# Router logits taken from the layer 1 attention map instead of from the normalised rows

### What is the reference?

```python
h = _layernorm(x) * (1 + ca) + sa                      # layer 1
x = x + ga * _L1_attn_ref(h, ...)
h = _layernorm(x) * (1 + cb) + sb
x = x + gb * _L1_ffn_ref(h, ...)
# in _L1_ffn_ref, E = 8 experts, K = 2:
logits = x @ router_w.T
probs = jax.nn.softmax(logits, axis=-1)
rw, sel = jax.lax.top_k(probs, K)
cw = zeros.at[token, sel].set(rw)
y = einsum('etf,efd->etd', silu(x @ w_gate) * (x @ w_up), w_down)   # per expert
shared = silu(x @ sw_gate) * (x @ sw_up) @ sw_down
out = einsum('te,etd->td', cw, y) + sigmoid(x @ gate_w.T) * shared
```

### What was edited?

The router's weights, scaled by 1 + cb, are centred: the mean over the width is taken off, so that the mean of X drops out of the product. They are multiplied by the map (MC, transposed first), which gives 9 columns MCX beside the 9 centred ones. With Z3T, 16 matmuls of 18 columns give both the share of the attention and that of the rows before it. VectorE multiplies the latter by the earlier deviation SD3, adds the former, multiplies by the new reciprocal deviation and adds the constant CB. The deviations now come from ScalarE's square root and VectorE's reciprocal. The normalised rows and their transposes are still made, for the experts and the shared expert, with the transposes of the last two groups behind the ranks; group 2 is normalised on GpSimd. The shared products come after the ranks, and the numbers of clock-holding matmuls (`FILL`) change. Renamed semaphores and declarations are cut from the diff.

```diff
@@ -28,7 +28,7 @@
 MAGIC = 1.5 * 2.0 ** 23
 SHIFT = 0.25
 UNIT = 1.0 / (D * SHIFT)
-FILL = (20, 4, 0, 0)
+FILL = (10, 16, 16)
 WARM = 5
 ...
@@ -232,9 +240,8 @@
-        NORMA, NORMD = (4, 4, 0, 2), (0, 0, 4, 2)
-        Z4A = [sum(NORMA[:g + 1]) for g in range(4)]
-        Z4D = [sum(NORMD[:g + 1]) for g in range(4)]
+        Z4A = (4, 8, 8, 12)
+        Z4P = (0, 0, 4, 4)
         @blk.sync
         def _(sp):
 ...
@@ -259,7 +266,7 @@
             sp.dma_start(WD1[:, NE, :, :], swd1).then_inc(s_we, 16)
             zv = z_dram.ap().rearrange("(t p) d -> p t d", p=128)
             sp.wait_ge(S("z4a"), Z4A[3])
-            sp.wait_ge(S("z4d"), Z4D[3])
+            sp.wait_ge(S("z4p"), Z4P[3])
             sp.wait_ge(S("weights"), 2)
             for g in range(4):
                 sp.dma_start(zv[:, 4 * g:4 * g + 4, :], Z3[:, 4 * g:4 * g + 4, :]).then_inc(S("z_rows"), 16)
 ...
@@ -298,9 +305,10 @@
             return (2, 5)[j] if p == 1 else j
-        OUT = (1, 5, 6, 0)
-        UB = (5, 3, 7, 5) + (7,) * 4
-        LB = (4, 7)
+        OUT = (1, 5, 6, 2)
+        UB = (5, 7, 3, 5) + (7,) * 4
+        NK = NE + 1
+        GRAM, VALUES, KEYS, OUTS, MAP, MAP_T = 0, 1, 3, 5, 7, 8
         def heads(ap):
 ...
@@ -448,6 +456,12 @@
                 if a is not None:
                     mid_tvT(a, 0)
                     mid_tvT(a, 1)
+                if i == 0:
+                    act.wait_ge(s_we, 96)
+                    act.wait_ge(S("one_c"), 2)
+                    nc.scalar.activation(RW[:, 0:NK], RT[:, :], ACT.Identity, scale=ONEC[:, 1, 1:2]).then_inc(S("rw"), 1)
+                    nc.scalar.activation(RW[:, NK:2 * NK], RT[:, :], ACT.Identity, scale=MOD[:, 1, 3:4])\
+                        .then_inc(S("rw"), 1)
                 if m is not None:
                     back_z2(m)
                     back_h2T(m)
 ...
@@ -455,6 +469,8 @@
                     front_hT(n)
+            act.wait_ge(S("constants_set"), 3)
+            nc.scalar.activation(TBS[:, 0:1], EPST[:, :], ACT.Sqrt)
             for g in range(4):
                 act.wait_ge(S("z3T_ps"), g + 1)
                 nc.scalar.activation(Z3T[:, 512 * g:512 * g + 512], B[6 + g % 2][:, :], ACT.Copy)\
 ...
@@ -463,28 +479,50 @@
 ...
+            act.wait_ge(S("l1_ps"), MAP_T + 1)
+            nc.scalar.activation(MCT[:, :], B[3][:, 128:256], ACT.Copy).then_inc(S("mcT"), 1)
+            act.wait_ge(S("l1_ps"), MAP_T + 2)
+            nc.scalar.activation(MCX[:, 0:NK], B[3][:, 256:256 + NK], ACT.Copy).then_inc(S("mcT"), 1)
+
+            def deviation(g):
+
+                ts = slice(4 * g, 4 * g + 4)
+                act.wait_ge(S("mv4"), 4 * g + 4)
+                nc.scalar.activation(SD4[:, ts], MV[:, 3, ts, 1], ACT.Sqrt, bias=EPST[:, :]).then_inc(S("sd4"), 1)
+
+            def norm4(g, a, b):
+                act.wait_ge(S("nm4"), g + 1)
+                for t in range(4 * g + a, 4 * g + b):
+                    nc.scalar.activation(Z4[:, t, :], X[:, t, :], ACT.Identity, bias=NM[:, t:t + 1],
+                                         scale=RS[:, 3, t:t + 1]).then_inc(S("z4a"), 1)
+
+            def h4T(g):
+                act.wait_ge(S("h4T_ps"), g + 1)
+                nc.scalar.activation(H4T[:, 512 * g:512 * g + 512], B[(0, 3)[g % 2]][:, :], ACT.Identity,
+                                     bias=MOD[:, 1, 3:4], scale=ONEC[:, 1, 1:2]).then_inc(S("h4T"), 1)
+
+            deviation(0)
+            deviation(1)
+            norm4(0, 0, 4)
+            deviation(2)
+            norm4(1, 0, 2)
+            deviation(3)
+            nc.scalar.activation(TBS[:, 1:2], EPST[:, :], ACT.Exp)
+            norm4(1, 2, 4)
+            norm4(3, 0, 4)
+            h4T(0)
             def shared_silu(n):
                 act.wait_ge(S("sgu_ps"), n + 1)
 ...
@@ -494,11 +532,13 @@
                 if n < 2:
                     nc.scalar.activation(US[n % 2], B[UB[n]][:, :], ACT.Copy).then_inc(S("u_sb"), 1)
-            shared_silu(0)
             act.wait_ge(S("rt_sub"), 2)
             nc.scalar.activation(PX[:, :, :], PR[:, :, :], ACT.Exp).then_inc(S("rt_exp"), 1)
             nc.scalar.activation(WK[1], WK[1], ACT.Exp).then_inc(S("rt_exp"), 1)
             nc.scalar.activation(GATE[:, :], LG[:, :, NE], ACT.Exp, scale=-1.0).then_inc(S("rt_exp"), 1)
+            for g in range(1, 4):
+                h4T(g)
+            shared_silu(0)
             shared_silu(1)
             shared_silu(2)
 ...
@@ -684,8 +724,9 @@
                 pe.wait_ge(S("wd0_ok"), 1)
                 pe.wait_ge(S("diag"), 3)
-                mm(B[7][:, 0:384], ones, DG[:, :, :].rearrange("p k d -> p (k d)"), start=True, stop=True)\
-                    .then_inc(S("rowb_ps"), 1)
+                mm(B[7][:, 0:384], ones, DG[:, :, :].rearrange("p k d -> p (k d)"), start=True, stop=True)
+                pe.wait_ge(S("rw"), 2)
+                mm(B[7][:, 384:384 + 2 * NK], ones, RW[:, :], start=True, stop=True).then_inc(S("rowb_ps"), 1)
             def z3T(g):
                 if g >= 2:
 ...
@@ -813,26 +854,35 @@
                               MC[:, :], start=True, stop=True)
                 last.then_inc(S("o_ps"), 1)
+            def router_weights(k):
+
+                if k == 0:
+                    mm(B[3][:, 128:256], MC[:, :], ident, start=True, stop=True, is_transpose=True)\
+                        .then_inc(S("l1_ps"), 1)
+                else:
+                    pe.wait_ge(S("mcT"), 1)
+                    pe.wait_ge(S("centred"), 2)
+                    mm(B[3][:, 256:256 + NK], MCT[:, :], MCX[:, NK:2 * NK], start=True, stop=True)\
+                        .then_inc(S("l1_ps"), 1)
+
+            def logits():
+
+                pe.wait_ge(S("mcT"), 2)
+                for t in range(T):
+                    last = mm(B[4][:, 2 * NK * t:2 * NK * t + 2 * NK], Z3T[:, 128 * t:128 * t + 128], MCX[:, :],
+                              start=True, stop=True)
+                last.then_inc(S("lg_ps"), 1)
+
             def h4T(g):
                 if g >= 2:
                     pe.wait_ge(S("h4T"), g - 1)
                 pe.wait_ge(S("z4a"), Z4A[g])
-                if Z4D[g]:
-                    pe.wait_ge(S("z4d"), Z4D[g])
+                if Z4P[g]:
+                    pe.wait_ge(S("z4p"), Z4P[g])
                 for t in range(4 * g, 4 * g + 4):
-                    last = mm(B[2 + g % 2][:, 128 * (t % 4):128 * (t % 4) + 128], Z4[:, t, :], ident,
+                    last = mm(B[(0, 3)[g % 2]][:, 128 * (t % 4):128 * (t % 4) + 128], Z4[:, t, :], ident,
                               start=True, stop=True, is_transpose=True)
                 last.then_inc(S("h4T_ps"), 1)
-
-            def logits(g):
-                if g == 2:
-                    pe.wait_ge(S("h4T_d"), 1)
-                else:
-                    pe.wait_ge(S("h4T"), min(g + 1, 3))
-                for t in range(4 * g, 4 * g + 4):
-                    last = mm(B[LB[g // 2]][:, 9 * t:9 * t + 9], H4T[:, 128 * t:128 * t + 128], RT[:, :],
-                              start=True, stop=True)
-                last.then_inc(S("lg_ps"), 1)
             def shared_gu(n, halves=(0, 1)):
 ...
@@ -840,6 +890,7 @@
                 g, f = n // 2, n % 2
                 cols = slice(512 * g, 512 * g + 512)
                 if 0 in halves:
+                    pe.wait_ge(S("h4T"), g + 1)
                     if n == 0:
                         pe.wait_ge(S("x3"), 3)
                     else:
 ...
@@ -847,7 +898,7 @@
                     mm(B[6][:, :], SGU[:, 128 * f:128 * f + 128], H4T[:, cols], start=True, stop=True)
                 if 1 in halves:
                     if n == 2:
-                        pe.wait_ge(S("picked"), 2)
+                        pe.wait_ge(S("h4T"), 4)
                     if n == 3:
                         pe.wait_ge(S("u_sb"), 1)
                     if n >= 4:
 ...
@@ -868,18 +919,23 @@
             pe.wait_ge(s_we, 96)
             pe.wait_ge(S("wd1_scaled"), NE + 1)
-            for g in range(4):
-                attend(g)
-            for g in range(5):
-                if g < 4:
-                    h4T(g)
-                if g >= 1:
-                    logits(g - 1)
-                if g < 4:
-                    stay_warm(FILL[g], 1)
+            attend(0)
+            router_weights(0)
+            attend(1)
+            router_weights(1)
+            attend(2)
+            attend(3)
+            logits()
+            pe.wait_ge(S("x3"), 1)
+            stay_warm(FILL[0], 1)
+            h4T(0)
+            stay_warm(FILL[1], 1)
+            h4T(1)
+            stay_warm(FILL[2], 1)
             def ranks():
                 pe.wait_ge(S("picked"), 2)
+                pe.wait_ge(S("x3"), 4)
                 M = MH[:, :, :].rearrange("p t e -> p (t e)")
                 for n in range(T + 1):
                     if n == 0:
 ...
@@ -904,10 +960,11 @@
                               start=(n % T == 0), stop=(n % T == T - 1))
                 last.then_inc(S("idx_ps"), 1)
```

(102 more changed lines are left out.)

1 line of the change is left out of this document (removed).

### What did one profiled run look like?

The page is one execution under the profiler, slowest core; times in us unless marked ns, Lnnn a source line. Parts: engine busy times, 40 slices in busy tenths (PEclk is TensorE's granted clock), DMA queues, the critical chain, the costliest instruction groups (busy, mean ns, idle before and its releaser), DMA issues.

```text
span 303.0 us, 4645 instructions
## 1 busy us (share of the span) xinstructions
PE 240.9 (79%) x1335; PEld 178.0 (59%) x1335; DVE 179.5 (59%) x563; ACT 116.4 (38%) x253; POOL 184.7 (61%) x281
## 2 busy tenths in 40 slices
PE   8838579979979999898769857899979897967400
PEld 3427468768778887596769326457546465443200
DVE  2373569984986886512561698476646663634505
ACT  1241247665674843334062470533333332332000
POOL 2468553998897883550180173777777777777530
PEclk9875989998997999999965797999999997999855
DMA  6997000000000000000000070222122122122177
GB/s 197 371 381 327 3 0 1 3 0 0 2 1 0 3 0 0 2 0 0 2 2 2 0 141 16 50 58 53 51 47 56 52 55 53 53 47 59 44 209 206
DMA packets 17144, 19.33 MB, mean 64 GB/s; under 512 B 2560, under 2 KB 14464, under 8 KB 16864
## 3 DMA queue, kind: packets, MB, share of 16 engines
q1 hardware_dynamic: 13904, 12.89, 13.5%
q0 software_dynamic: 2496, 5.16, 6.9%
q10 hardware_dynamic: 720, 0.98, 0.9%
HBM read 14.36 MB, written 4.67 MB: 63 GB/s over the span
## 4 chain that ended last, share of the span: by engine, by line
PE 39%; DVE 8%; DMA 8%; POOL 6%; issue 5%; ACT 2%; SPq 2%; POOLq 0%; DVEq 0%
PE bank L930 6%; PE bank L948 5%; DMA WM<-z_rows,GI 4%; PE bank L864 3%; PE bank L645 3%; PE bank L632 3%; POOL WM L1571 2%; PE bank L847 2%; DMA y_rows<-W,DI 2%; PE bank L833 2%; DVE P L1308 2%; PE bank L604 2%; PE bank L855 2%; DMA W1s<-y_rows 2%; SPq L272 2%
## 5 line engine op out<-in xcount | busy, mean ns | idle before, releaser
L1571 POOL DMA_INDIRECT WM<-z_rows,GI x39 | 37.9, 971 | 16.0 <-issue 7.3
L1579 POOL DMA_INDIRECT y_rows<-W,DI x39 | 38.4, 986 | 13.3 <-issue 8.2
L930 PE MATMUL bank<-WGU,W 128*128 x78 | 40.8, 607 | 0.0
L1362 DVE TENSOR_SCALAR W<-bank,WROW 128x128 f32<-128x128 f32 x39 | 13.7, 351 | 32.3 <-PE bank L948 22.4
L527 ACT ACTIVATE W<-bank 128x256 f32<-128x256 f32 x39 | 15.0, 383 | 44.1 <-PE bank L930 44.1
L948 PE MATMUL bank<-WD1g,A 128*128 x156 | 26.8, 295 | 2.1 <-DVE A L1355 2.1
L948 PEld LDWEIGHTS bank<-WD1g,A 128*128 128x128 f32 x156 | 20.9, 195 | 10.5 <-issue 9.2
L632 PE MATMUL bank<-H2T,WGU 128*128 128x256 f32 x96 | 24.4, 380 | 0.0
L922 PEld LDWEIGHTS bank<-CF,WM 128*128 128x128 f32 x39 | 5.5, 142 | 31.1 <-DMA WM<-z_rows,GI 25.9
L520 ACT ACTIVATE W<-bank,MOD,ONEC 128x128 f32<-128x128 f32 x39 | 17.7, 454 | 9.9 <-PE bank L922 9.9
L1417 POOL TENSOR_TENSOR RS<-VE,minus_half 128x2 f32<-128x2 f32 (+1 forms) x24 | 19.8, 825 | 2.0
(11 more groups left out here) (209 smaller groups left out, 551.4 us busy)
## 6 DMA issues: line engine op xcount, KB each, us to landing
WGU<-wgu_dram SPq DMA_DIRECT2D x1, 2048.0 KB, 10.5
W1s<-y_rows SPq DMA_DIRECT2D x6, 256.0 KB, 5.2
z_rows<-Z SPq DMA_DIRECT2D x4, 260.0 KB, 4.9
X<-x_in_dram SPq DMA_DIRECT2D x4, 256.0 KB, 8.7
WD<-wd_dram SPq DMA_DIRECT2D x1, 1024.0 KB, 11.3
out_dram<-X SPq DMA_DIRECT2D x4, 256.0 KB, 2.6
WM<-wmod_dram ACTq DMA_DIRECT2D x2, 384.0 KB, 7.0
WM<-z_rows,GI POOLq DMA_INDIRECT x39, 2.6
```

What stands on the lines that cost most here:

```text
L930: mm(B[2 + j % 2][:, :], XT[j % 3], w[:, bass.ds(e * (2 * FE), 2 * FE)], start=True, stop=True)\
L1571: G.indirect_dma_start(GX[j % GATHERS], None, z_dram.ap(), bass.IndirectOffsetOnAxis(GI[:, j:j + 1].bitcast(U32), 0))\
L1579: G.indirect_dma_start(y_dram.ap(), bass.IndirectOffsetOnAxis(DI[:, j:j + 1].bitcast(U32), 0), YX[j % SCATTERS], None).then_inc(S(f"scatte ...
```

### How fast was the old version?

| | |
|---|---|
| time, median of three runs | 302.46 us |
| the profiled execution's own time | 304.81 us |
| its span | 303.0 us |
| TensorE matmul busy | 240.9 us (79%) |
| VectorE busy | 179.5 us (59%) |
| ScalarE busy | 116.4 us (38%) |
| GpSimd busy | 184.7 us (61%) |
| mean granted clock | 0.893 |
| share of the chain that ended last: PE, DVE, DMA, POOL | 39%, 8%, 8%, 6% |

### Faster or slower?

Run time went down by 3.5%.

The changed kernel takes 291.65 us, the median of four runs (291.14 to 294.09), against 302.91 us (300.72 to 304.14, four runs). The ratio is 0.9652 with a 95% interval of 0.9572 to 0.9732. The profiled execution took 291.14 us with a span of 289.3 us, at a mean granted clock of 0.938 (0.893 before).

What follows compares the result with a forecast made beforehand. One serial path from the layer 1 map to the first expert was taken as the bound. Ranks 10 us earlier, less losses behind them, left 7 us (last places matmuls 185.0 to 177.8): 295.8 us, between 291.5 and 299.8.

Steps and rivals of the forecast that it cites:

- Taking the logits from the map starts picking 10.3 us earlier: Layer 1 router: logit matmuls run beside the attention, so picking starts near 156.5 instead of 166.85 us.
- The preparation in layer 0 costs nothing: Router's preparation in layer 0: some small operations in a stage with waits, counted as nothing.
- Three of the ten microseconds are lost behind the ranks: Ranks to last places matmuls: transposes and shared products moved behind the ranks cut the 10 us gain to 7.
- the last places matmuls: End of the routing path before the experts: forecast to end near 177.8 us, against 185.0 before.
- GpSimd's token one-hots: Behind the ranks: 3.98 us of GpSimd work, standing behind two shared products; the moved work was estimated to end near 176.5.
- The low clock as the danger: Shared products: low clock leaves about 4 us gain; lasting into first experts, with one-hots waiting, 304 us; slower chance 0.04.
- The root: VectorE ahead of picking: three small reciprocal pairs added, costing some 1.4 us.

### Why was the prediction right, and where its sizes were off?

**The main cause.** Before, picking the experts waited for deviations, normalising, transposes, evacuations and logits, and started 20.66 us after the layer 1 map. With the logits taken from the map it starts 9.26 us after it, straight behind the statistics, and the indices for the gathers are copied 28.44 us after the map in place of 38.86. These 10.4 us are the greater part of the 13.7 us between the two traced executions; the median went from 302.91 to 291.65 us. Making VectorE wait 3.3 us ahead of picking in the changed kernel brought the copy 4.2 us later and the median to 294.84 us, 3.2 us above that of the changed kernel in an earlier series of runs, so this is the path that sets the end.

**What the 10.4 us are made of.** With the clock held at 1.00 in the kernel before, by small matmuls in TensorE's idle gap, 4.8 us came back with no other edit (38.86 to 34.07 us, median 298.62 against 303.32). The long chain was dear partly because it ran on TensorE just after a gap that let the clock fall to 0.50, the 1.2 GHz level, for 16 us. TensorE: Matmul & The Clock Gate in the Trainium skill says in its part 1 that "the default state is throttled, and activity releases the throttle"; the traces agree, with 0.50 after the gap (0.35 us busy of 4) and 1.00 where the gap was filled. A gap is not all of it: in the changed kernel with picking held the clock was at 0.61 in 4 us of which TensorE was busy for 3.70, behind 4 us in which it never rested. The other 5.4 to 5.6 us stay with the clock held, and with the clock held and the root added as well (33.83 us). Up to 1.25 us of them are the added matmuls, which stand in that chain themselves; 4.1 us or more are the dependence, with the order of work that its removal allows, and no run separates the two. The kernel before had such matmuls in its chain too:

```profile
155.35 2.13 PE bank L703 x20
...
159.85 0.44 PE bank L703 x4
```

The rows for the transposes behind the first of these were ready at 156.28 us (ScalarE normalised them from 154.63 on, in 1.65 us), so up to 1.6 us of the old chain may have been the holding of a clock that it did not hold. No run takes them out.

**How large the gain is depends on the execution it is set against.** The 4.8 us were read against an execution that had lost its clock (304.81 us, mean clock 0.893). In one series of runs the kernel before took 296.50 and 299.08 us in its two executions with the higher mean clock (0.929 and 0.918), and the same kernel with the clock held 296.28 to 298.80 us: no difference that can be seen. Against the mean of those two the changed kernel without its clock-holding matmuls, at 290.96 us, gained 6.8 us. In another series 11 of 19 executions of the kernel before had a median of 296.38 us at 0.924 or more, 4.7 us above the 291.65 of the changed kernel. So the change is worth 11.3 us against executions of 300.72 to 304.14 us, and some 5 to 7 us, by these two estimates, against its executions at the higher mean clock. That those kept the clock in this stage is likely but was not traced.

**Taking the logits from the map starts picking 10.3 us earlier: the right mechanism, and a little more.** It was 11.4 us counted from the map (20.66 to 9.26), with the four added operations on the logits then inside picking. From its first operation to the use of the ranks it took 5.61 us, where the prediction had about 6.2 us. The ranks came 11.74 us earlier, not 10.

**The preparation in layer 0 costs nothing: not contradicted.** The map came at 144.38 us, and at 142.54 to 146.19 us in the other traces, of kernels with and without the preparation; a cost of some tenths can't be seen in that.

**Three of the ten microseconds are lost behind the ranks: mis-sized.** This is the step that failed. From the use of the ranks to the index copy it was 12.25 us before and 13.57 after, so 1.3 us were lost, not 3. The mechanism was right, only less of it: shared products and GpSimd's and ScalarE's work did move behind the ranks, and the last places matmuls now wait for ScalarE. But the prediction let GpSimd's token one-hots end at 176.5 us, 30.3 after the map; they ended at 171.64, 27.3 after it. The chain of waits of the changed kernel shows the queue that did form (start us, us, what):

```profile
160.69 0.78 ACT Z3T L513
161.47 0.02 issue
161.48 1.28 ACT L531
162.77 0.01 issue
162.78 0.61 ACT QKV L531
163.38 0.14 issue
163.52 1.10 PE bank L898 x2
164.62 0.87 PE bank L906 x2
...
168.84 2.34 ACT P L548 x8
171.18 0.02 issue
171.20 1.07 ACT P L551
172.27 0.05 issue
172.32 0.48 PE bank L959 x8
```

ScalarE's evacuation, its table load, three shared silus with a pair of shared products between each two, and its own one-hots follow each other. In the section What ACT_TABLE_LOAD costs of ScalarE: Activation LUTs, the Trainium skill gives about 1283 ns for the load, which the 1.28 us here meets, and a drain of about 1380 ns beside it, which this row does not show: the next activation starts at 162.78, 1.30 us after the load began.

**The low clock as the danger: it did not come as priced.** The prediction priced a low clock through the shared products at 3 us of the gain and built its way to a slower kernel on it. In the traced execution of the changed kernel the clock stayed at 1.00 from the map to the copy. Where it fell to 0.50 across the ranks, with the clock-holding matmuls taken out, the index copy came only 0.8 us later and the median was 290.96 us. In two other variants it was also low just behind the ranks: with picking held (0.75 and 0.83 in two windows of 4 us) the way from the ranks to the copy was 0.8 us longer than in the changed kernel, and with the power put back (0.74 in one window) 1.3 us. A low clock through all the shared products occurred in no trace. That the clock's return in the old stage would itself be about half of the gain was in none of the prediction's terms; the time was contained, unnamed, in the early start of picking.

**The root: priced as a cost, and needed.** The prediction had it as 1.4 us more on VectorE. It was 0.7: the last statistics started 8.97 us after the map, against 8.24 before. In the kernel before it alone changed nothing (38.80 us against 38.86 from map to index copy, median 302.60 against 303.32). But with the power put back into the changed kernel VectorE waited 3.09 us for the last factor, and the copy came 3.5 us later, with a median of 294.69 us (of a later series). The gains of the parts don't add up, since each shows only where the one before it has left the path.

**The number held narrowly, and in part by luck.** The 291.65 us lie 0.15 us above the lower end of the stated 291.5 to 299.8 us. The forecast named no dependence of the old time on how much of the stage ran at the low clock, and the kernel before, with no edit, took from 294.87 to 299.08 us at the higher mean clocks and up to 305.08 us at the lower ones; against its executions of 296.50 and 299.08 us the same kernel would have gained some 5 us less than against those of the first measurement.

The median fell by 11.3 us, where 6.7 were forecast; the prediction's own terms (185.0 to 177.8 us for the last places matmuls) give 7.2. Of the difference of 4.6 us, 1.6 come from the earlier ranks (11.7 against 10.1) and 1.6 from the smaller loss behind them (1.3 against 2.9). For the rest the executions of the kernel before lie too far apart to say.

### What carries over to other kernels?

When a decision (routing, sorting, picking) waits for a long chain of data preparation, ask whether it can be computed from the operands of an earlier linear step; the rest of the preparation then goes where engines idle. Read first how much of such a chain is TensorE at its low clock after a gap. Filling the gap is a one-line test: here it returned nearly half of the 10.4 us against the execution that had lost the clock, and nothing against executions of the same kernel with a higher mean clock. And judge a part of a change within the whole of it: the root was worth nothing alone and about 3 us in company.

### What did the runs show of the hardware?

VectorE's half-precision one-hots take very different times. Three instructions of the same shape in the changed kernel, and in the one without its clock-holding matmuls (each line: min/median/max in ns, first and last start):

```profile
L1383 DVE TENSOR_TENSOR P<-CH,ROW x3: 1219/2285/2285, 163.5 to 166.8; 128x1024 f16<-128x1024 f16 x3
```

```profile
L1383 DVE TENSOR_TENSOR P<-CH,ROW x3: 1212/1217/2292, 162.9 to 166.3; 128x1024 f16<-128x1024 f16 x3
```

They take about 1.2 us or about 2.3 us, and which of the two goes with what GpSimd was doing when they started. In the changed kernel the first started at 163.5 us, ahead of GpSimd's product (164.01 to 165.81), and took 1.22 us though that product began while it ran. The second and third started at 164.6 and 166.8 us, with a product of GpSimd under way (the next from 166.74 to 168.02), and took 2.29 us each. Without the clock-holding matmuls the third started at 166.3 us, ahead of GpSimd's product at 166.59, and took 1.21 us. An operation of VectorE on one partition (312 elements) took 1.51 us in the changed kernel, with GpSimd's one-hots under way, and 0.47 us in the kernel before with GpSimd idle. In its section 8, Key points, the Trainium skill's GPSIMD Engine Reference says that GpSimd shares its SBUF interfaces with VectorE, with contention where VectorE has two SBUF inputs; these rows fit that. That it is the cause was read from the order of the starts and not tested.

The other surprise is the spread of the kernel before with no edit: 294.87 to 299.08 us in 13 executions at mean clocks of 0.918 to 0.934, and 299.88 to 305.08 us in 13 at 0.887 to 0.912. With the clock held it had 0.925 to 0.935 in four executions. It may be that some of its executions keep the clock through the last transposes; the one that was traced lost it there, so this stays a reading of the means.
